# Mixture of depths: four parts in flight with two PSUM banks each, in place of two pairs with four banks each

## The diff under test

All four parts are in flight: `ps` becomes four parts with two banks each, and every tile exists once per part. Each part passes 15 stages; part p is at stage t - p in step t, so there are 18 steps, and every engine goes through the active parts, oldest first, in each step. The scores are now made with operands of 32 contraction rows (4 heads at a time): 256 matmuls of 64 columns instead of 128 of 256 columns, and `kM` holds 4 heads' spread where it held 16. The scatter contracts 32 rows at a time over two sequences (256 columns) instead of 128 rows over four (512 columns). The key spreading, shared by DVE, ACT and POOL before, is one POOL instruction per part; the softmax scaling and the weighting of the finished rows go from DVE to POOL; the copies into `hT` go from DVE to ACT; epsilon is added in the ACT square root, no longer by a DVE instruction. Seven weight tables are loaded behind the index table instead of ahead of it. Many buffers now share memory.

```diff
-        items = []
+        soon, later = [], []
...
-                items.append((t[:], ap.broadcast_to(shape) if name in SPREAD else ap))
+                big = name[2:] in ("wqkv", "place", "wo", "w1", "w2", "vown", "ln2")
+                (later if big else soon).append((t[:], ap.broadcast_to(shape) if name in SPREAD else ap))
...
-        packed = f.sb("packed", [S, B, 2 * K16])
+        gT = f.sb("gT", [128, PARTS, FF // 128, PG * R])
+
+        packed = gT[:, 0:2].rearrange("p s c r -> p (s c r)").rearrange("p (b k) -> p b k", b=B)
+        MT = gT[:, 2].rearrange("p c r -> p (c r)").rearrange("p (g r) -> p g r", g=GROUPS)
...
-        ps = f.ps("ps", [128, 2, 4, 512])
...
+        ps = f.ps("ps", [128, PARTS, 2, 512])
...
-        pairs = [(0, 1), (2, 3)]
...
-        def spread_keys(eng, s, a, b):
-
-            return eng.tensor_tensor(kM[:, s, :, :, a:b].rearrange("p g b h k -> p (g b) h k"),
-                                     kT[:, s].rearrange("p (b k) -> p b k", k=K16).unsqueeze(2).to_broadcast([D, PG * NB, b - a, K16]),
-                                     w["head"][:, a:b].unsqueeze(1).unsqueeze(3).to_broadcast([D, PG * NB, b - a, K16]), ALU.mult)
...
+        def at_stage(t):
+
+            return [(p, t - p) for p in range(PARTS) if 0 <= t - p < STAGES]
...
-            for dst, src in items:
-                sp.dma_start(dst, src).then_inc(landed, 16)
+            for dst, src in soon:
+                sp.dma_start(dst, src).then_inc(soon_in, 16)
...
+            sp.dma_start(packed.rearrange("p b k -> p (b k)"), flat).then_inc(pk_in, 16)
+            for dst, src in later:
+                sp.dma_start(dst, src).then_inc(landed, 16)
...
+                                        keep[:, b].unsqueeze(2).to_broadcast([S, OB, D]), ALU.mult).then_inc(xk_sb, 1)
+
+            def spread_keys(p):
+                done(pool, qT_sb, p)
+                nc.gpsimd.tensor_tensor(kM[:, p], kT[:, p].rearrange("p (b k) -> p b k", k=K16).unsqueeze(2).to_broadcast([D, OB, 4, K16]),
+                                        w["head"][:].unsqueeze(1).unsqueeze(3).to_broadcast([D, OB, 4, K16]), ALU.mult).then_inc(kb_sb, 1)
+
+            def normalize(p):
+                done(pool, ru_sb, p)
+                nc.gpsimd.tensor_tensor(sm[:, p].rearrange("p i g h k -> p (i g h) k"), sc[:, p].rearrange("p i g h k -> p (i g h) k"),
+                                        ru[:, p].rearrange("p i g h -> p (i g h)").unsqueeze(2).to_broadcast([R, PG * H, K16]),
+                                        ALU.mult).then_inc(pn_sb, 1)
+
+            def weigh(p):
+                done(pool, x2_sb, p)
+                done(pool, sel_sb, p)
+                nc.gpsimd.tensor_tensor(xw[:, p], x2[:, p].unsqueeze(2).to_broadcast([R, PG, 2, D]),
+                                        wP[:, p].unsqueeze(3).to_broadcast([R, PG, 2, D]), ALU.mult).then_inc(xw_sb, 1)
+
+            pool.wait_ge(soon_in, 16 * len(soon))
+            for t in range(STAGES + PARTS - 1):
+                for p, at in at_stage(t):
+                    if at == 3:
+                        spread_keys(p)
+                    if at == 5:
+                        normalize(p)
+                    if at == 6:
+                        lower(p)
+                    if at == 11:
+                        weigh(p)
 
         @block.vector
...
+            stats_by = {}
+            counted = 0
+            operands(0)
+            kept()
+            for t in range(STAGES + PARTS - 1):
+                for p, at in at_stage(t):
+                    if at == 0:
+                        select(p)
+                        mean(p, xs_sb, ms_sb)
+                    if at == 2:
+                        rotate(p)
+                    if at == 3:
...
+                    if at == 4:
+                        done(dve, v1_ps, p)
+                        own_values(p, 1, 0).then_inc(v1_sb, 1)
+                        done(dve, v2_ps, p)
...
+                        add_rows(p, 1, sb_ps, rb_sb)
+                    if at == 14:
+                        shift(p)
+                for p, at in at_stage(t):
+                    if at == 0:
+                        scale_rows(p, xsel, std_sb, rs_sb, hn_sb)
+                        if p + 1 < PARTS:
+                            operands(p + 1)
+                    if at == 4:
...
+                        mean(p, sq2_sb, ms2_sb)
+                for p, at in at_stage(t):
+                    if at == 8:
+                        scale_rows(p, x1, std2_sb, rs2_sb, hn2_sb)
+                    if at == 12:
+                        statistics(p, 0, ra_sb)
+                        counted += OB // 2
+                    if at == 13:
+                        statistics(p, 1, rb_sb)
+                        counted += OB // 2
+                        stats_by[p] = counted
+                        constants(p)
+                    if at == 14 and p >= 2:
+                        normal(p)
+
...
+            def scores(p):
+                done(pe, kb_sb, p)
+                done(pe, v2_sb, p)
+                done(pe, v3_sb, p)
+                for jj in range(2):
+                    if jj == 1:
+                        pe.wait_ge(s_ps, 16 * p + 8)
                     for g in range(PG):
...
+                        for odd in range(2):
+                            for c in range(4):
+                                for i in range(2):
+                                    j, b = 2 * i + jj, 2 * c + odd
+                                    rows, k = window(b), slice(32 * j, 32 * j + 32)
+                                    last = mm(ps[rows, p, i, 128 * g + 64 * jj:128 * g + 64 * jj + 64],
+                                              GM[k, p, g, R * b + rows.start:R * b + rows.stop],
+                                              kM[k, p, NB * g + b].rearrange("p h k -> p (h k)"), start=odd == 0, stop=odd == 1)
+                                    if g == PG - 1 and odd == 1:
+                                        last.then_inc(s_ps, 1)
...
-                    for g in range(PG):
-                        for b in TURNS:
-                            rows = slice(b // 2 * 32, b // 2 * 32 + 32)
-                            last = mm(ps[rows, s, 3, 256 * g:256 * g + 256], qM[:, s, g, R * b + rows.start:R * b + rows.stop],
-                                      kM[:, s, g, b].rearrange("p h k -> p (h k)"), start=b % 2 == 0, stop=b % 2 == 1)
-                    last.then_inc(s_ps, 1)
...
-                    for g in range(PG):
-                        for i in range(2):
-                            last = mm(ps[:, s, 2 * g + i, :], GT[:, s, g, :], VM[:, s, 4 * i:4 * i + 4, g, :], start=True, stop=True)
...
+            def scatter(p, half, sem):
+                for g in range(PG):
+                    for i in range(2):
+                        k = slice(64 * half + 32 * i, 64 * half + 32 * i + 32)
+                        last = mm(ps[:, p, i, 256 * g:256 * g + 256], GT[k, p, g, :], xw[k, p, g].rearrange("p b d -> p (b d)"),
+                                  start=True, stop=True)
+                        if g == PG - 1:
+                            last.then_inc(sem, 1)
...
```

More of the change, by code:

```diff
@@ L1938, in _ @@
         def _(pool):
[L1939 to L1949, removed]
+            nc.gpsimd.memset(GM[:, 2:4], 0.0).then_inc(zero_pool, 1)
@@ L2017, in scale_rows, with operands @@
-            def scale_rows(p, s, src, std_sem, rs_sem, sem):
-                done(dve, std_sem, p)
-                vec.reciprocal(rs[:, s], std[:, s]).then_inc(rs_sem, 1)
-                done(dve, rs_sem, p)
[L2021 to L2026, removed]
+            def operands(p):
+                dve.wait_ge(g_sb, 1)
+                if p < 2:
+                    dve.wait_ge(zero_act, 1)
+                else:
+                    dve.wait_ge(zero_pool, 1)
+                for g in range(PG):
+                    last = vec.tensor_copy(diag(p, g), G[:, PG * p + g, :].rearrange("p (b k) -> p b k", b=NB))
+                last.then_inc(gm_sb, 1)
@@ new lines, in mean, with scale_rows, rotate @@
+            def mean(p, ready, sem):
+                done(dve, ready, p)
+                vec.tensor_reduce(ms[:, p], sq[:, p], AX.X, ALU.add).then_inc(sem, 1)
+            def scale_rows(p, src, ready, rs_sem, sem):
+                done(dve, ready, p)
+                vec.reciprocal(rs[:, p], std[:, p]).then_inc(rs_sem, 1)
+                done(dve, rs_sem, p)
+                vec.tensor_tensor(hn[:, p], src[:, p], rs[:, p].unsqueeze(2).to_broadcast([R, PG, D]), ALU.mult).then_inc(sem, 1)
+            def rotate(p):
+                done(dve, qk_ps, p)
+                done(dve, sel_sb, p)
+                src = ps[:, p, 1, :].rearrange("p (g e i) -> p g e i", g=PG, i=4)
+                for dst, which in ((qc, 0), (qs, 1)):
+                    seq(vec.tensor_tensor(dst[:, p].rearrange("p g e t i -> p g (e t) i"), src,
```

(261 more changed lines are left out.)

500 lines of the change are left out of this document (147 added, 353 removed).

## The computation

```python
k = int(CAP * s)                                   # 16 of s = 128
topv, topi = jax.lax.top_k(weights, k)             # weights: (64, 128)
sel_mask = (weights > topv[:, -1:]).astype(x.dtype)
sel_idx = jnp.sort(topi[:, :k - 1], axis=1)
x_sel, pos_sel, w_sel = x[bidx, sel_idx], position_ids[bidx, sel_idx], weights[bidx, sel_idx]
hn = rmsnorm(x_sel, ln1)
q, kk, v = rope(heads(hn @ wq), pos_sel), rope(heads(hn @ wk), pos_sel), heads(hn @ wv)
sc = jnp.einsum('bhqd,bhkd->bhqk', q, kk) / sqrt(hd) + m_sel[:, None]
o = einsum('bhqk,bhkd->bhqd', softmax(sc), v) @ wo
x1 = x_sel + o
x2 = x1 + gelu(rmsnorm(x1, ln2) @ w1) @ w2
out = zeros_like(x).at[bidx, sel_idx].set(x2 * w_sel[..., None])
y = layernorm(x + out + x * (1.0 - sel_mask)[..., None])
```

## Where the time went without the edit

| | |
|---|---|
| median time | 2140.18 us |
| the profiled execution's own time | 2143.59 us |
| its span | 2141.8 us |
| mean granted TensorE clock | 0.942 |
| PE busy over the span | 1937.1 us (90%) |
| DVE | 1406.0 us (66%) |
| ACT | 1132.4 us (53%) |
| POOL | 804.9 us (38%) |

### Its profile

The page is one execution under the profiler, slowest core; times in us unless marked ns, Lnnn a source line. Parts: engine busy times, 40 slices in busy tenths (PEclk is TensorE's granted clock), DMA queues, the critical chain, the costliest instruction groups (busy, mean ns, idle before and its releaser), DMA issues. The chain is left out here.

```text
span 2141.8 us, 52378 instructions
## 1 busy us (share of the span) xinstructions
PE 1937.1 (90%) x17543; PEld 1368.4 (64%) x17543; DVE 1406.0 (66%) x3153; ACT 1132.4 (53%) x2463; POOL 804.9 (38%) x800
## 2 busy tenths in 40 slices
PE   7999889999889999999989999989999999984764
PEld 6999756666544444444437764468888888883543
DVE  4777679999735455455438954457777777774575
ACT  4777578888733333333326633345656665652233
POOL 1111178888623333333334410024444444441020
PEclk9999879999979999999999989999999999995776
DMA  4522211211123121211110017742232222211002
GB/s 173 151 39 39 35 50 52 57 53 51 40 89 116 79 80 40 79 79 44 74 40 0 0 79 303 306 143 77 84 86 84 77 84 86 86 50 51 1 16 64
DMA packets 132798, 167.92 MB, mean 78 GB/s; under 512 B 7545, under 2 KB 121465, under 8 KB 122873
## 3 DMA queue, kind: packets, MB, share of 16 engines
q1 hardware_dynamic: 132004, 166.52, 24.0%
q10 hardware_dynamic: 720, 0.46, 0.1%
HBM read 117.90 MB, written 48.79 MB: 78 GB/s over the span
## 5 line engine op out<-in xcount | busy, mean ns | idle before, releaser
L1518 POOL TENSOR_TENSOR e_pn<-e_p,e_rc 128x1232 f32<-128x1232 f32 x64 | 219.5, 3429 | 179.1 <-DVE e_rc L1751 179.1
L882 POOL TENSOR_TENSOR c_gu<-c_tb,c_sg 128x512 f32<-128x512 f32 x128 | 161.8, 1264 | 332.3 <-PE c_ps_y L927 164.9
L1016 ACT ACTIVATE c_sg<-c_ps_a 128x512 f32<-128x512 f32 x160 | 95.5, 597 | 239.5 <-PE c_ps_b L912 239.4
L1603 PE MATMUL e_ps<-e_vo,EW 128*128 128x128 f32 x1280 | 175.2, 277 | 2.9 <-ACT EW L1671 2.9
L1572 PE MATMUL e_ps<-cT,e_g 128*128 (+1 forms) x1024 | 166.8, 296 | 5.2 <-ACT EW L1658 5.2
L911 PE MATMUL c_ps_a<-c_h,w_c_w 128*128 128x512 f32 x320 | 167.3, 604 | 0.0
L1671 ACT ACTIVATE EW<-e_ps 128x512 f32<-128x512 f32 (+1 forms) x192 | 99.9, 522 | 123.7 <-PE e_ps L1592 123.7
L912 PE MATMUL c_ps_b<-c_h,w_c_w 128*128 128x512 f32 x320 | 164.3, 595 | 0.0
L927 PE MATMUL c_ps_y<-c_gu,w_c_w 128*128 128x512 f32 x320 | 163.3, 592 | 0.5 <-POOL c_gu L882 0.5
L1603 PEld LDWEIGHTS e_ps<-e_vo,EW 128*128 128x128 f32 x1280 | 160.3, 193 | 3.8 <-issue 3.8
L1559 PE MATMUL e_ps<-EW,e_xT 128*128 128x308 f32 x512 | 147.8, 429 | 12.4 <-ACT EW L1658 12.4
(11 more groups left out here) (383 smaller groups left out, 4525.0 us busy)
## 6 DMA issues: line engine op xcount, KB each, us to landing
e_vo<-vo_dram SPq DMA_DIRECT2D x64, 640.0 KB, 4.6
vo_dram<-e_vb SPq DMA_DIRECT2D x38, 1024.0 KB, 3.9
c_cb<-cb_dram SPq DMA_DIRECT2D x32, 1024.0 KB, 5.6
b_vb<-ctxb_dram SPq DMA_DIRECT2D x64, 208.0 KB, 2.4
XT<-xT_dram SPq DMA_DIRECT2D x1, 3584.0 KB, 12.3
a_xa<-x_dram SPq DMA_DIRECT2D x1, 3584.0 KB, 21.8
sums_dram<-a_xa SPq DMA_DIRECT2D x14, 256.0 KB, 3.6
X<-sums_dram SPq DMA_DIRECT2D x7, 512.0 KB
```

What stands on the lines that cost most here:

```text
L882: nc.gpsimd.tensor_tensor(gu[:, i % GR, :], tb[:, i % 2, :], sg[:, q, :], ALU.mult).then_inc(gp_sb, 1)
L1518: nc.gpsimd.tensor_tensor(pn[:, s % 2, 0:SC, :], p[:, s % 2].rearrange("p h k -> p k h"), rc[:, s % 2].unsqueeze(1).to_broadcast([S, SC, H ...
L1603: last = nc.tensor.matmul(ps_y[:, 0:D], pT[:, s % 2, j, :], vo[:, s, j, :], start=j == 0, stop=j == PC - 1)
```

## Measured

Faster: a run takes 2.3% less time than it did.

| | before | after |
|---|---|---|
| median time, us | 2141.3 (4 runs) | 2090.78 (4 runs, 2089.73 to 2092.98) |
| ratio, 95% interval | 1 | 0.9767 (0.975 to 0.9784) |
| span of the profiled execution, us | 2141.8 | 2091.0 |
| last phase: first load issued to the end of the span | 208.3 | 155.5 |
| of it, until the one-hot matrix G can be made | 15.1 | 11.6 |

What follows compares the result with a forecast made beforehand. It saw no saturated engine, but a chain of waits over PE, DVE and ACT through two pairs in turn. PE's 110 us plus 40 gives 150 for 180; with 3 us for loads, about 33 less: 2106 us, range 2088 to 2124.

Steps and rivals of the forecast that it cites:

- no engine was saturated in the last phase: Mixture of depths, last 187 us: PE busy 116.8 us and DVE 113.9, at a mean granted clock of 0.70.
- four parts in flight would fill the gaps: Last phase: gaps of one part filled by three others, 150 us where it takes 180 from the gather on.
- the 33 us that it adds up: Whole kernel: 30 us less from the gather on, plus 3 us from the loads, about 33 us.
- PE stays near 110 us: Last phase: PE's busy time stays near 110 us and PE becomes the longest engine.
- about 40 us that no overlap hides: Last phase: first part's start, last part's adds, statistics and normalization, in-order waits in 18 steps; an estimate added to PE.
- the narrow score matmuls might take back what the scatter saves: PE, last phase: scatter's 14.3 us should halve; 256 narrow score matmuls replacing 128 wide ones may take back that much.
- Seven loads behind the index table, 3 us: Start of the last phase: seven loads, each 0.43 us of issue on the chain, leave the queue: 3 us.
- The rival, POOL holding DVE up: Last phase: POOL's more numerous products delay DVE; wave no shorter, about 2147 us; chance of slower by over 0.2%: 0.06.
- the sign: Rotation's last product: 1284 ns for 256 elements a partition, while the weighting needs 2292 ns for 2048.

## Review

### Why the prediction was right, and which of its terms was off

- **Direction and place.** It said that no engine was saturated in the last phase and that four parts in flight would fill the gaps, to 2106 us within 2088 to 2124. The kernel takes 2090.78 us instead of 2141.3, inside the range but 15 us under the likeliest time (2140.18 less the 33 us that it adds up gives 2107, not 2106). All of the gain is in the last phase: 208.3 us before, 155.5 after.
- **The main cause that the runs show** is that four parts are in flight where two were. With the new code but only two parts in flight the kernel took 2114.89 us, so going from two to four gives about 22 of the 50 us. Part of it may be order and not overlap: with two in flight the first pair's normalizations stood on the chain of the second pair, whose first stages took about 6 us longer. The narrow scores alone, put into the old kernel, cost it 2 to 7 us, and the row-pair scatter alone gave it 3 to 8 us; the product of the two ratios is 0.9995, no difference. So these two cheaper forms, by themselves, are not the gain.
- **The term that failed: "PE stays near 110 us".** PE was busy for 96.9 us. With two parts in flight the very same instructions took 112.8 us, so the figure held for the old density of work. (Both include 3 to 5 us of products with the attention mask, which stood ahead of the stretch that the 110 was taken from.) Four parts fill PE's gaps, the mean granted clock goes from 0.70 to 0.79, and matmuls get shorter: the later gathers take 0.57 us for 16 where they took 1.01. The overlap paid twice, and the second payment was not foreseen. The other term, about 40 us that no overlap hides (the first part's start, the last part's end, waits in each step), was met: 137.1 minus 96.9 is 40.2 us. Of these, 20.1 lie in the last 29 us, 5.4 in the first 22, and nearly all the rest in the 50 us in the middle.
- **The scores.** It said that the narrow score matmuls might take back what the scatter saves. PE's busy time for them did not change (8.2 and 8.1 us), although they are four times as many (512 recorded, 128 before), not twice, as it had them. The cost shows only where they lie on the chain: 6.05 us in place of 2.80 in a pair of the old kernel.
- **Seven loads behind the index table, 3 us.** By the trace the one-hot matrix G can be made 3.5 us sooner after the first load is issued; 8 loads are left ahead of the table, and 15 stood there before (the text ahead says 16). Put back alone, the old order made the new kernel about 9 us slower (4 to 13), so 3 us is too small. The forecast counted only the issue; with the bulk loads ahead the table's store also took longer to land, 3.79 us against 1.68, and the stretch from G on was 2.6 us longer.
- **A term that was not counted.** Before, 4.9 us of products with the attention mask stood between the one-hot matrix and the first gather; after, the gather comes first. It starts 1.2 us after the making of that matrix begins and not 6.9. Of the 5.7 us, 3.1 come back behind the first gather, where such products still hold the chain, so about 2.6 are won.
- **The rival, POOL holding DVE up.** POOL is busy for 30.4 us where it was 25.4, and DVE does wait for POOL's instructions: one of 2 elements took 1.70 us beside a product of 3.6 us and 0.17 us without it. But DVE's busy time fell from 114.9 to 81.3 us, and the rotation's last product, whose 1284 ns in the mean the prediction took as the sign, takes 418. In the old kernel, moving that product behind the key spreading was no gain but 2 to 6 us slower, since longer DVE instructions then waited.
- **What stays open.** About 27 of the 50 us are gained already with the new code and two parts in flight. The order of the loads accounts for 4 to 13 of them (as measured with four parts in flight), and the scores and the scatter for nothing together. The rest, some 14 to 23 us, was not isolated. By the trace, each pair takes about 10 us less (86.9 and 99.4 us in the old kernel, 76.5 and 88.7 with the new code and two in flight). One part is now a stage behind the other instead of in the same one: the old chain has 7.8 us of DVE softmax for both parts of a pair, then 6.95 us of PE for both, and in the new one 3.58 us of that PE work is left on it. Moving the softmax scaling, the row weighting and the copies into `hT` away from DVE is in it too. That these are the causes is argued, not shown.

### What to carry to other kernels

Where the chain of waits hops between engines and none is saturated, try more independent pieces in flight, a stage apart; buffers and PSUM banks are the price, and a form of an operation that costs a little time alone (here the narrow scores) can be worth taking if it frees the room. When estimating such a change, don't carry over PE's busy time at the old clock: read how long the same matmul takes in a dense stretch. Put bulk loads behind a small transfer that the chain waits for: here they delayed its landing as well as its issue. Then look for what still waits only because of its place in an engine's order.

### What the runs showed of the hardware

- The same 1282 instructions of the last phase kept PE busy for 112.8 us at a mean granted clock of 0.70 with two parts in flight, and for 96.9 us at 0.79 with four. A clock raised ahead of the work did not last: with eight dummy matmuls the first part's gathers ran at a granted clock of 1.00 (0.64 and 0.57 us for 16), and the next part's, after PE had stood idle for 3 us, at 0.50 (1.01 us).
- A DVE instruction that meets a POOL instruction can last until POOL's ends, however small it is: a copy of 16 elements per partition took 1.60 us beside a POOL memset, and 0.15 us in the old kernel, without one. The memset ended at 1939.44 us, the copy at 1939.46:

```profile
1935.50 3.94 POOL L1944 MEMSET mod_GM<- 128x4608 f32 x1 [12.34 <-POOLq L50]
```

```profile
1937.86 1.60 DVE L2007 COPY mod_pack<-mod_top 64x16 f32<-64x16 f32 x1
```

- Matmuls of 32 rows by 64 columns cost PE as much in all as a quarter of their number with 128 rows and 256 columns (8.1 against 8.2 us busy), so cutting both dimensions saved nothing.
- A small store behind bulk loads on one queue landed late: the index table's took 3.18 to 4.21 us in the five traces with all 15 loads of the phase ahead of it, and 1.68 to 1.70 us in the three with only 8.
- In-order queues are what the wave still pays for. The first part's scores, with their maximum subtracted, were ready for the exponential at 1991.16 us. But in ACT's order the copies of a younger part stand ahead of it, and these waited 10.99 us for PE; the exponential started at 1998.02 us, and PE, which needed what follows from it, stood idle for 3.80 us. Whether another order helps was not tried.

```profile
1995.01 0.45 ACT L2223 ACTIVATE mod_GM<-mod_ps 128x128 f32<-128x128 f32 x2 [10.99 <-PE mod_ps L2401]
```

```profile
2000.94 1.05 PE L2434 MATMUL mod_ps<-identity,mod_sm 128*128 128x128 f32 x4 [3.80 <-POOL mod_sm L1960]
```
